# Two of the thirteen ranking rounds moved ahead of the wait for layer 0's gathered rows

**Trace summary.** One profiled execution on the slowest core, in us unless ns is written; L12 is line 12 of the kernel. 1 busy time (PEld: TensorE's weight loads), 2 busy tenths in 40 slices (PEclk: granted clock), 3 DMA queues, 4 the chain that ended last, 5 costly groups with the idle time before them and its releaser, 6 DMA issues. The chain is left out here.

```text
span 4044.3 us, 79158 instructions
## 1 busy us (share of the span) xinstructions
PE 2723.1 (67%) x13203; PEld 1849.0 (46%) x13204; DVE 3068.5 (76%) x8772; ACT 2182.2 (54%) x10013; POOL 2457.1 (61%) x2379
## 2 busy tenths in 40 slices
PE   0311466658888766999995766768767777757663
PEld 0210244434444445777774444445545555544442
DVE  6886544457777776999998888754279999988886
ACT  2000344458888800666663666312169999966663
POOL 0787777557777763777773555300067777756663
PEclk9955555579999987999997999989889999989998
DMA  2111100033333413666673555311178888855554
GB/s 72 27 17 25 34 2 1 1 114 103 101 101 102 91 30 97 204 201 202 207 205 94 161 158 161 86 53 57 54 211 247 253 249 250 250 166 154 154 152 119
DMA packets 247586, 502.10 MB, mean 124 GB/s; under 512 B 64306, under 2 KB 149529, under 8 KB 246524
## 3 DMA queue, kind: packets, MB, share of 16 engines
q0 software_dynamic: 133424, 358.39, 31.4%
q1 hardware_dynamic: 113930, 139.89, 11.0%
q10 hardware_dynamic: 170, 3.20, 0.2%
HBM read 415.67 MB, written 85.55 MB: 124 GB/s over the span
## 5 line engine op out<-in xcount | busy, mean ns | idle before, releaser
L255 POOL DMA_INDIRECT rec_src<-front_src_sorted,front_src_place x416 | 467.9, 1125 | 209.7 <-issue 129.8
L1914 PE MATMUL l3b_ps<-l_hid_src,l3b_sel_turned 126*128 x1760 | 445.3, 396 | 147.2 <-DVE l3b_hid L1945 147.2
L1889 ACT ACTIVATE l3b_hid<-l3b_hid 128x129 f32<-128x129 f32 x1760 | 519.9, 297 | 44.7 <-DVE l3b_hid L1951 42.1
L190 POOL DMA_INDIRECT l_rows<-tab_h,edge_others x440 | 419.1, 952 | 199.7 <-issue 125.1
L1914 PEld LDWEIGHTS l3b_ps<-l_hid_src,l3b_sel_turned 126*128 126x128 f32 x1760 | 319.3, 191 | 236.0 <-issue 198.3
L1871 POOL DMA_INDIRECT l3b_rows<-tab_dst,edge_others x275 | 318.8, 1159 | 118.7 <-issue 69.2
L2055 PE MATMUL l3c_ps<-l3c_weighted,l3c_sel 128*125 128x260 f32 x880 | 259.4, 429 | 149.5 <-ACT l3c_weighted L2036 84.7
L1499 POOL DMA_INDIRECT l2c_rows<-tab_kv,dst_pieces x220 | 208.3, 947 | 209.4 <-DVE l2c_weighted L1554 63.2
L1526 PE MATMUL l2c_ps<-l2c_weighted,l2c_sel 128*125 128x260 f32 x880 | 253.1, 413 | 119.4 <-DVE l_v L285 90.8
L2024 POOL DMA_INDIRECT l3c_rows<-tab_both,l_feats_at x275 | 264.3, 961 | 113.0 <-issue 57.1
L1889 ACT ACTIVATION_READ_ACCUMULATOR l3b_hid<-l3b_hid (+1 forms) x1760 | 328.4, 187 | 0.0
(11 more groups left out here) (378 smaller groups left out, 7735.8 us busy)
## 6 DMA issues: line engine op xcount, KB each, us to landing
v_edges<-l2a_rows SPq DMA_DIRECT2D x110, 256.0 KB
l2c_rows<-v_edges SPq DMA_DIRECT2D x110, 256.0 KB
feats_edges<-l3b_rows_both SPq DMA_DIRECT2D x55, 256.0 KB
l3c_rows<-feats_edges SPq DMA_DIRECT2D x55, 256.0 KB
tab_both<-l3a_both_out SPq DMA_DIRECT2D x5, 1889.6 KB
l_rows<-tab_h,edge_others POOLq DMA_INDIRECT x440
feats_edges<-l3b_rows_both SPq DMA_DIRECT2D x55, 128.0 KB
l3c_rows<-feats_edges SPq DMA_DIRECT2D x55, 128.0 KB
```

What stands on the lines that cost most here:

```text
L190: pool.indirect_dma_start(rows(k, j), None, table, bass.IndirectOffsetOnAxis(ap=index[:, tile:tile + 1], axis=0)).then_inc(got[k], 16)
L255: pool.indirect_dma_start(rec, bass.IndirectOffsetOnAxis(ap=place[:, k:k + 1], axis=0), records[:, k, :], None).then_inc(group_done[n % 2] ...
L1889: last = act.activation(units, units, ACT.Copy, accum_out=score[:, bass.ds((i * RING + k) * UT + j, 1), hd])
L1914: last = pe.matmul(ps[:, 2 + 2 * j + half, 0:HA // 2], sel_turned[0:NR + 1, k, j, :], hid_src[:, bass.ds(buckets[k * UT + j], 1), half * ( ...
```

**Starting point.**

| what | us |
|---|---|
| median of the runs | 4041.77 |
| profiled execution, its time / its span | 4046.08 / 4044.3 |
| DVE busy over the span | 3068.5 (76%) |
| PE, ACT, POOL busy over the span | 2723.1, 2182.2, 2457.1 |
| POOL scatters (line 255), stretch 371 to 383, DVE mixing | 10, busy 9.26 |
| POOL scatters (line 255), stretch 500 to 700, DVE ranking | 138, busy 155.25 |
| stretches 500 to 600 and 600 to 700, DVE busy | 40.95 and 41.18 |
| first DMA issue of layer 1 | at 816.62 |

**Computes.**

```python
edge_index = jnp.stack([src, dst])
h = relu(layernorm(x))
# layer 0: attention logits of edge n, for the first n edges; rows of x @ W picked by col
xt = (h @ weight).reshape(-1, 4, 64)
alpha = softmax(leaky_relu(einsum(xt[row], attn_l) + einsum(xt[col], attn_r), 0.01), axis=1)
tmp = einsum('nh,nhd->nd', alpha[:n], xt[col[:n]])
x = x + broadcast_to(tmp[:, None, :], (n, 4, 64)).reshape(n, 256)
# layer 1: mean over the edges of a node
h = relu(layernorm(x))
agg = segment_sum(h[nbr], dst, n); mean = agg / max(count, 1)
x = x + h @ W1.T + b1 + mean @ W2.T + b2
# layers 2 and 3: attention along the same edges, with segment softmax and segment sums
...
```

**Modification.** The weight copy of layer 1 (which frees the PSUM that the rank uses), the first flags and rounds 0 and 1 of the rank stand ahead of DVE's wait for the picks. The other eleven rounds stay behind the normalisation, in one loop. PE and ACT have the same order of rounds: PE had its rounds in one piece anyway; ACT now does its exp of layer 0 and its square root of layer 1 between round 1 and round 2. POOL's program isn't changed.

```diff
+RANK_EARLY = 2
...
+def first(i):
+    return isinstance(i, int) and i == 0
...
         @block.tensor
-            each_round(pe, NBLK // 4, rank)
+            for i in range(RANK_EARLY):
+                rank(i)
+            with pe.Fori(RANK_EARLY, NBLK // 4) as i:
+                rank(i)
...
         @block.vector
             buckets_of_tiles(1)
+            dve.wait_ge(w1_loaded, 64)
+            dve.wait_ge(w1_turned, 1)
+            dve.tensor_copy(w[:].rearrange("p k i d -> p (k i) d"), ps_turned[:, 0:4, 0:D]).then_inc(w1_ready, 1)
+            make_flags(0, 0, 0).then_inc(flags_made, 1)
+            make_flags(0, 1, 0).then_inc(flags_made, 1)
+            dve.sem_inc(edge_ready, 2)
+            for i in range(RANK_EARLY):
+                rank(i)
             dve.wait_ge(picked_ready, 2 * NB * 16)
...
-            dve.wait_ge(w1_loaded, 64)
-            dve.wait_ge(w1_turned, 1)
-            dve.tensor_copy(w[:].rearrange("p k i d -> p (k i) d"), ps_turned[:, 0:4, 0:D]).then_inc(w1_ready, 1)
             center(step, c["x"][:], None, moments, stats, var_ready)
...
-            make_flags(0, 0, 0).then_inc(flags_made, 1)
-            make_flags(0, 1, 0).then_inc(flags_made, 1)
-            dve.sem_inc(edge_ready, 2)
-            each_round(dve, NBLK // 4, rank)
+            with dve.Fori(RANK_EARLY, NBLK // 4) as i:
+                rank(i)
             dve.wait_ge(slots_ready, NBLK - 1)
...
         @block.scalar
             act.activation(stats[:, 2, :], stats[:, 1, :], ACT.Sqrt).then_inc(std_ready, 1)
-            act.wait_ge(logits_ready, 1)
-            act.activation(alpha[:, 1], alpha[:, 0], ACT.Exp).then_inc(exps_ready, 1)
-            act.wait_ge(var_ready, 1)
-            act.activation(stats[:, 2, :], stats[:, 1, :], ACT.Sqrt).then_inc(std_1_ready, 1)
...
-            each_round(act, NBLK // 4, rank)
+            for i in range(RANK_EARLY):
+                rank(i)
+            act.wait_ge(logits_ready, 1)
+            act.activation(alpha[:, 1], alpha[:, 0], ACT.Exp).then_inc(exps_ready, 1)
+            act.wait_ge(var_ready, 1)
+            act.activation(stats[:, 2, :], stats[:, 1, :], ACT.Sqrt).then_inc(std_1_ready, 1)
+            with act.Fori(RANK_EARLY, NBLK // 4) as i:
+                rank(i)
             take_same(NBLK // 4, -1, 1)
```

More of the change, by code:

```diff
@@ L549, in rank @@
                             last.then_inc(same_ps, 1)
-                        if n or not isinstance(i, int):
+                        if n or not first(i):
                             wait_for(pe, same_ready, at(i, 8, 2 * (n - 1) + half + 1))
@@ L724, in _, with pick_hits, rank @@
             buckets_of_tiles(1)
+            def pick_hits(i, n):
+                dve.wait_ge(hits_added, at(i, 4 * BLK, (n + 1) * BLK))
+                dve.tensor_tensor(hits[:], ps_hits[:, n % 2, 0:BLK * 2 * NKEY].rearrange("p (j k b) -> p j k b", j=BLK, k=2),
+                                  of_part[:, n % 4].unsqueeze(2).to_broadcast([128, BLK, 2, NKEY]), ALU.mult).then_inc(hits_picked, 1)
+                dve.wait_ge(hits_picked, at(i, 4, n + 1))
+                dve.tensor_reduce(slot_of[:, bass.ds(i * 4 * BLK + n * BLK, BLK)], hits[:], AX.XY, ALU.add).then_inc(slots_ready, 1)
+            def rank(i):
+                for n in range(4):
+                    m = (n + 1) % 2
+                    dve.wait_ge(hist_added, at(i, 4 * BLK, (n + 1) * BLK))
+                    dve.tensor_scalar(carry[:], ps_nodes, float(BASE), float(BASE), ALU.is_ge, ALU.mult).then_inc(edge_step, 1)
+                    dve.wait_ge(edge_step, at(i, 4, n + 1))
+                    dve.tensor_tensor(base[:, m, 0, :], ps_nodes, carry[:], ALU.subtract).then_inc(edge_ready, 1)
+                    dve.tensor_tensor(base[:, m, BLK, :], base[:, 1 - m, BLK, :], carry[:], ALU.add).then_inc(edge_ready, 1)
+                    wait_for(dve, slots_ready, at(i, 4, n - 1))
+                    make_flags(i, n, 2).then_inc(flags_made, 1)
+                    if n or not first(i):
+                        dve.wait_ge(slots_ready, at(i, 4, n - 1)) if (n > 1 or not first(i)) else None
+                        pick_hits(i, n - 1)
+            dve.wait_ge(w1_loaded, 64)
[6 more added lines that the diff above has]
+                rank(i)
             dve.wait_ge(picked_ready, 2 * NB * 16)
@@ L845, in rank @@
                         act.copy(base[:, n % 2, j, :], ps_nodes).then_inc(base_ready, 1)
-                        if j == 1 and (n or not isinstance(i, int)):
+                        if j == 1 and (n or not first(i)):
                             take_same(i, n - 1, 1)
```

**Effect.** The kernel now needs 0.57% less time.

The kernel takes 4017.42 us (median of four runs, 4014.92 to 4020.89) against 4041.53 us before (four runs, 4041.16 to 4042.05): ratio 0.9943, 95% interval 0.9931 to 0.9955, or 24.1 us less. The profiled execution took 4017.39 us (span 4015.6).

The account below looks back on a forecast made before the run. The PE, ACT and DVE rank chain set the front's end at 815.4; with DVE 29.5 us earlier, near 786, POOL's landing near 790 would bound it, gaining 25.5 us: 4016.3 us, range 4009 to 4026.

Parts of the forecast that it names:

- POOL had slack: End of the front phase: POOL's side done near 786.4, DVE's at 815.36, so POOL has 29 us of slack.
- the idle time is the source: DVE's wait for the picks: rank work fills its 26.84 us of idling; DVE returns near 406, after they landed.
- The terms of DVE's side: DVE's part of the front: 26.8 - 1.3 + 4 = 29.5 us earlier, ending near 786.
- a new wait for the transposed weights: Layer 1's weight copy, moved ahead of the picks, waits for PE's transposes: about 1.3 us lost.
- the seam: Block 8: PE and ACT work through it some 25 us before DVE ends the normalisation, saving DVE's 4 us wait.
- POOL becomes the limit: End of the front: POOL's landing near 790 sets it, DVE's few us beyond become slack; gain 25.5 us.
- POOL's own slowdown: POOL's picks and scatters: some 25 us more beside ranking, 1.12 us a scatter against 0.93, costing 3 to 4 us.
- The price of the slower side: POOL slowed 0.1 us on each of 304 remaining DMAs: front ends about 817, kernel 4045 us; slower given 0.02.
- 1.8 us for the landing: POOL's DMAs: a landing takes about 1.8 us from issue, so POOL's side is done near 786.4 before the change.
- The rest of the kernel: From layer 1 on: everything shifts as it is, keeping the front's gain of 25.5 us.

**Why the prediction was right in its total, and which of its terms were not.**

**The main cause of the outcome.** DVE stood idle for 26.84 us until layer 0's gathered rows (the picks, which POOL issues) had landed, and its rank by destination set the end of the first phase. POOL had slack: 29 us up to the landing of its last scatter, as the prediction counted, but 24.4 us once its own way out of the phase is counted (784.55 + 7.68 = 792.23 against 816.62). The change puts rank work into that idle time. DVE's part then ends 30.96 us earlier (784.40 against 815.36), but POOL's scatters now set the end, and layer 1 starts 25.11 us earlier (791.51 against 816.62). The gain is thus POOL's true slack and the 0.7 us by which POOL itself ended earlier. The measured gain of the whole kernel is 24.1 us, ratio 0.9943 (0.9931 to 0.9955); 25.5 us, to 4016.3 us, were forecast, and 4017.42 us measured.

**That the idle time is the source: right.** With one round of ranking moved instead of two, DVE also met no idle time before the mixing, and the kernel took 4015.05 us, the same within the spread.

**The terms of DVE's side: right.** Forecast were 26.8 us filled, 1.3 us of a new wait for the transposed weights (measured 1.37), and 4 us won at the seam between the moved rounds and the rest, where PE and ACT do a block's chain while DVE still normalises. ACT came free 20 us before DVE ended the normalisation, where 25 were read; either is long enough. With ACT held back until the normalisation was over, that block waited 4.34 us instead of 0.34. Forecast were 29.5 us in all, against 30.96 measured; the phase's own start was about 0.5 us earlier in the trace after (344.17 against 344.72), and the remaining 0.9 us aren't attributed.

**That POOL becomes the limit: right, and this is where 6 us of DVE's 31 went.** With POOL's last 16 scatters left out, layer 1 started at 785.67, 1.25 us behind DVE. The same omission in the kernel before moved nothing (816.76 against 816.62; ratio 0.9995). With eight scatters more, layer 1 started 12.8 us later, though DVE ended at 783.83, no later than with the change alone.

**The step that failed: POOL's own slowdown.** The prediction gave POOL an estimated 3 to 4 us more, since more of its time would lie beside ranking (1.12 us a scatter there against 0.93 beside the mixing). Measured was none: its last scatter ended at 783.83 against 784.55, 0.7 us earlier, of which 0.5 are the earlier start. The rate of 0.93 was a misreading. It is 9.26 us of busy time over ten scatters, but the stretch from 371 to 383 cuts off the start of the first and the end of the last; in full the ten took 10.15 us, 1.02 each, and none less than 0.95. Over a longer stretch the two rates are nearly equal. A query of line 255's scatters in the kernel before, columns as in the windows view (length, POOL busy and count, clock, DMA share, GB/s):

```profile
370.00:434.00 64.00, 49.52 (x46) 0.50 0.03 3
434.00:790.00 356.00, 272.92 (x242) 0.56 0.05 11
```

Beside the mixing and the normalisation a scatter took 1.08 us (49.52/46), beside ranking 1.13 us (272.92/242), a difference of 0.05 us.

These averages hide two kinds of scatters. From 470 on in the trace after, the 43 that start while DVE runs the large operation that makes a block's flags took 1.81 us on average and ended 0.8 us behind that operation; the other 174 took 0.96. So ranking slows about one of POOL's DMAs in each block. Timelines of DVE and POOL in the early rounds, first at a pick, then at a scatter:

```profile
368.40 1.22 DVE L705 TENSOR_TENSOR front_arena<-front_iota_h,front_pos_h 128x1024 f16<-128x1024 f16 x1
368.56 2.13 POOL L475 DMA_INDIRECT front_picked_left<-tab_left,front_row_idx  x1 [0.31 <-issue]
...
381.50 0.96 POOL L260 DMA_INDIRECT rec_src<-front_src_sorted,front_src_place  x1 [0.30 <-issue]
382.31 1.22 DVE L705 TENSOR_TENSOR front_arena<-front_iota_h,front_pos_h 128x1024 f16<-128x1024 f16 x1
382.76 1.60 POOL L260 DMA_INDIRECT rec_src<-front_src_sorted,front_src_place  x1 [0.30 <-issue]
384.66 0.96 POOL L260 DMA_INDIRECT rec_src<-front_src_sorted,front_src_place  x1 [0.30 <-issue]
```

The scatter at 381.50 started ahead of the flags operation and kept its 0.96 us; the one at 382.76 started inside it and took 1.60. Most picks beside the early rounds took 1.20 us, as beside an idle DVE, since they started outside such an operation or at its very end; the one that started 0.16 us into it took 2.13. The Trainium skill (SBUF — State Buffer, the section on who interferes with whom) says that a DVE instruction with two SBUF inputs contends with a GpSimd instruction that reads SBUF. The flags operation has two SBUF inputs, and POOL's indirect DMAs read their row numbers from SBUF; the durations above agree with that page, but no run here took the flags operation away, so the cause is not shown.

**The price of the slower side.** The prediction put a front that ends at 817 at 4045 us; 817 is 1.6 us behind DVE's old end of 815.36, so its own numbers give 4041.8 + 1.6 = 4043.4 us. The kernel didn't go that way.

**The step that was left out: POOL's own way out of the phase.** The prediction took 1.8 us for the landing and otherwise carried over the 1.26 us that lie between the last engine and layer 1's first DMA. A mark placed on POOL behind its wait showed the landing done 1.25 us behind the last issue's end, so that part was sound (the median from issue to landing is 2.1 us). But 6.3 us lay between that mark and layer 1's first DMA. That is 5 us that the prediction did not have. They are cancelled by the 3 to 4 us put down for a slowdown that didn't come, by POOL's end 0.7 us earlier and by a landing 0.5 us shorter: POOL's end counts as 790.25 (791.51 less 1.26), where 790 was forecast. The total was good partly by this luck.

**The rest of the kernel.** That everything behind shifts as it is holds on the median (24.1 us against 25.1 at the start of layer 1). Two single profiles differ by 28.7 us (spans 4044.3 and 4015.6), as told below.

**What to carry to other kernels.**

Idle time of the engine that sets the end is worth filling with its own later work, and the gain is the idle time filled, as long as the engine that was second has slack: work out that slack first, and take as the second engine's end not its last instruction but the moment when the others are released. Take a rate from a stretch long enough that instructions cut off at its edges don't count. One round of ranking was enough here; moving more only moves it. Once the second engine is the limit, further savings on the first, like the 4 us at the seam, are slack.

**What had not been expected of the hardware.**

Leaving a phase is not the same price for each engine. Where DVE set the end, the next phase's first DMA came 1.26 us behind DVE's last instruction (1.25 us in the run with 16 scatters fewer). Where POOL set it, it came 7.68, 7.68, 7.69 and 7.66 us behind the end of its last scatter (with the change, with one round moved, with ACT held, and with the mark), of which the landing is 1.25 us, and 8.27 us with the eight scatters more. In the run with ACT held, DVE's last instruction ended 3.3 us behind POOL's landing, and layer 1 still started 7.69 us behind POOL's last scatter. What POOL does in the remaining 6.3 us isn't seen in the traces and stays open.

Single executions also differ more in the later layers than the gain's error would suggest. Layer 2's weighted sums took 458 us in the profile before and 470 us in the one after, at a mean granted TensorE clock of 0.93 and 0.90. The windows view of the two (length, then busy time of PE, PEld, DVE, ACT and POOL, granted clock, DMA share, GB/s):

```profile
2175.00:2633.00 458.00, 298.52 (x1088) 184.80 (x1086) 382.86 (x1228) 248.59 (x1108) 208.31 (x220) 0.93 0.43 127
```
```profile
2150.00:2620.00 470.00, 306.43 (x1089) 191.31 (x1087) 383.85 (x1228) 248.37 (x1107) 209.55 (x220) 0.90 0.42 123
```

It isn't the change that does it: with one round moved early the same stage took 457 us at 0.93, and with the change and 16 scatters left out 471 us at 0.90. Why the clock is granted differently there wasn't pursued. A comparison of two single profiles would have been off by 12 us in this stage alone, half of the gain; the start of the next phase, close behind the change, was the better measure.
